# A recommendation tower on one core: gathers, transposes, pair products and layer 0 at earlier places in a group, half of W1 loaded later

**Trace summary.** The page is one execution under the profiler, slowest core; times in us unless marked ns, Lnnn a source line. Parts: engine busy times, 40 slices in busy tenths (PEclk is TensorE's granted clock), DMA queues, the critical chain, the costliest instruction groups (busy, mean ns, idle before and its releaser), DMA issues.

```text
span 739.2 us, 10349 instructions
## 1 busy us (share of the span) xinstructions
PE 661.5 (89%) x2890; PEld 493.3 (67%) x2890; DVE 510.1 (69%) x1325; ACT 460.4 (62%) x1607; POOL 448.5 (61%) x439
## 2 busy tenths in 40 slices
PE   1978989898998998989899898989989899898997
PEld 0765857575696665757588575756659767575777
DVE  4576877787745777869772686778775568696880
ACT  3344958676645675849474485766754658494981
POOL 6875775858545485858663477585855448553440
PEclk9999999999999999999999999999999999999999
DMA  6437311304040050404122022040504005040000
GB/s 210 121 98 241 110 39 45 89 20 113 4 126 7 2 131 3 129 6 106 30 65 65 7 61 74 19 114 3 131 4 127 7 2 128 7 124 8 1 1 1
DMA packets 45968, 47.64 MB, mean 64 GB/s; under 512 B 17687, under 2 KB 30214, under 8 KB 45783
## 3 DMA queue, kind: packets, MB, share of 16 engines
q1 hardware_dynamic: 39135, 42.56, 20.9%
q0 software_dynamic: 5664, 1.38, 2.5%
q10 hardware_dynamic: 1111, 3.05, 1.3%
HBM read 40.40 MB, written 5.24 MB: 62 GB/s over the span
## 4 chain that ended last, share of the span: by engine, by line
PE 75%; DVE 12%; ACT 6%; DMA 3%; issue 3%; SPq 1%; POOL 1%; ACTq 0%; DVEq 0%
PE ring L578 16%; PE ring L576 16%; PE ring L577 16%; PE cur_ps L615 12%; DVE z L472 6%; DVE prod L493 6%; PE aux L631 5%; ACT prod L348 4%; PE aux L625 4%; PE aux L643 1%; PE aux L594 1%; PE aux L648 1%; DMA eg<-tables,idx 1%; DMA x_by_field<-eg 1%; ACT s_sb L376 1%
## 5 line engine op out<-in xcount | busy, mean ns | idle before, releaser
L348 ACT ACTIVATE prod<-ring,xr 128x128 f32<-128x128 f32 x1472 | 415.4, 375 | 200.4 <-PE ring L578 192.1
L493 DVE SCALAR_TENSOR_TENSOR prod<-ring,xr,prod 128x128 f32<-128x128 f32 x1024 | 286.2, 343 | 184.8 <-PE ring L578 166.8
L576 PE MATMUL ring<-w1hi,chi 128*128 128x512 f32 (+1 forms) x640 | 310.3, 485 | 0.9 <-DVE clo L479 0.9
L578 PE MATMUL ring<-w1hi,clo 128*128 128x512 f32 (+1 forms) x640 | 250.5, 391 | 0.0
L577 PE MATMUL ring<-w1lo,chi 128*128 128x512 f32 (+1 forms) x640 | 250.3, 391 | 0.0
L303 POOL DMA_INDIRECT eg<-tables,idx x177 | 189.9, 1073 | 48.1 <-issue 46.2
L576 PEld LDWEIGHTS ring<-w1hi,chi 128*128 128x128 f32 x640 | 121.2, 189 | 52.3 <-issue 24.5
L577 PEld LDWEIGHTS ring<-w1lo,chi 128*128 128x128 f32 x640 | 121.6, 190 | 50.4 <-issue 24.8
L315 POOL TENSOR_TENSOR prod<-prod 128x512 f32<-128x512 f32 x64 | 94.9, 1483 | 94.3 <-DVE prod L493 92.1
L615 PE MATMUL cur_ps<-z,w_sb 120*128 120x512 f32 x210 | 112.4, 617 | 43.8 <-DVE z L472 43.4
L578 PEld LDWEIGHTS ring<-w1hi,clo 128*128 128x128 f32 x640 | 120.9, 189 | 25.9
(11 more groups left out here) (61 smaller groups left out, 225.9 us busy)
## 6 DMA issues: line engine op xcount, KB each, us to landing
z<-x_by_field SPq DMA_DIRECT2D x105, 240.0 KB, 5.6
a<-x_by_field SPq DMA_DIRECT2D x15, 240.0 KB
x_by_field<-eg SPq DMA_DIRECT2D x30, 110.0 KB
eg<-tables,idx POOLq DMA_INDIRECT x177, 2.6
w_sb<-w SPq DMA_DIRECT2D x1, 2496.0 KB, 9.5
xbd<-xr SPq DMA_DIRECT2D x128, 10.0 KB, 1.8
s_sb<-w ACTq DMA_DIRECT2D x3, 640.0 KB, 9.5
x_by_field<-eg SPq DMA_DIRECT2D x15, 100.0 KB
```

The lines of the kernel that those rows point to most:

```text
L348: ins = nc.scalar.activation(prod[:, t % 2, FQ * k + i, :], bank(t, q)[:, i * H:(i + 1) * H], ACT.Copy, scale=xr[:, g % 2, n, f:f + 1])
L493: ins = nc.vector.scalar_tensor_tensor(out=v, in0=bank(t, q)[:, i * H:(i + 1) * H], scalar=xr[:, g % 2, n, f:f + 1], in1=v, op0=ALU.mult, ...
L576: nc.tensor.matmul(o, chi[:, g % 2, c], w1hi[:, w], start=True, stop=False)
L578: nc.tensor.matmul(o, clo[:, g % 2, c], w1hi[:, w], start=False, stop=True).then_inc(t_ready, 1)
```

**Timings so far.**

| what | before |
|---|---|
| time, median of 3 runs | 741.29 us (740.25 to 741.81) |
| the profiled execution | 741.2 us, span 739.2 us |
| TensorE (PE) busy | 661.5 us, 89% |
| VectorE (DVE) busy | 510.1 us, 69% |
| ScalarE (ACT) busy | 460.4 us, 62% |
| GpSimd (POOL) busy | 448.5 us, 61% |
| granted TensorE clock, mean | 0.995 |
| chain that ended last | PE 75%, DVE 12%, ACT 6%, DMA 3%, issue 3% |

**Reference program.**

```python
B, F0, D = (256, 39, 16)          # b is 512 here
x0 = inputs                       # (b, 39, 16), gathered rows
xk = inputs
for W in (f0, f1, f2):
    z = jnp.einsum('bfd,bgd->bfgd', x0, xk).reshape(b, f * g, d)
    cur = jnp.einsum('bpd,pm->bmd', z, W)
    outs.append(cur)
    xk = cur
result = jnp.sum(jnp.concatenate(outs, axis=1), axis=-1)      # sums over d
...
h = jnp.concatenate([result, dense_ctx], axis=1)              # 384 + 16
h = jnp.maximum(h @ W_top1 + b_top1, 0.0)                     # 512
h = jnp.maximum(h @ W_top2 + b_top2, 0.0)                     # 256
y = h @ W_top3
```

**Change tried.** The places inside a group change, with places of their own for the first group (`*_0`), whose own data arrive late. Transposes go from quad 20 to 12, layer 0 from quads 25 to 34 to quads 20 to 29, and the pair products from VectorE's quads 9 to 12 to 6 to 9. In a turn, layer 2 and the dense layers move one to three quads later. The gathers shift by one tile: the first three of a group are issued in the last tile of the group three ahead of it, and the rest in the next three tiles (before: in the four tiles of the group two ahead). Parts 2 and 3 of W1 are loaded on the sync queue behind the first half group's reads of x, and split after the first half group's layer 0. The matmuls that are run ahead of the data go from 20 in one piece to 14, 8 and 8. At the end VectorE makes the last tile's sums and half of the ReLUs, and the second dense layer takes each quarter of its input as it comes.

```diff
-Z_AFTER = (9, 10, 11, 12)
-R_AT, R_OUT_AFTER = 20, 13
-L0_AT = (25, 27, 28, 30, 31, 33, 34)
-CHI_AFTER, CLO_AFTER, SUM_AFTER = 21, 14, 15
-
-HALF_Z_AFTER = (0, 1, 2, 3)
-HALF_R_AT, HALF_R_OUT_AFTER = 8, 5
-HALF_L0_AT = (7, 8, 9, 10, 11, 12, 13)
+Z_AFTER = (6, 7, 8, 9)
+R_AT, R_OUT_AFTER = 12, 7
+L0_AT = (20, 22, 23, 25, 26, 28, 29)
+CHI_AFTER, CLO_AFTER, SUM_AFTER = 18, 12, 14
+L2_AT, Z2_AFTER = 14, 8
+H1_AT, H1_AFTER = 17, 10
+H2_AT, H2_AFTER = 24, 14
+Y_AT, Y_AFTER = 31, 19
+
+HALF_Z_AFTER = (1, 2, 3, 4)
+HALF_R_AT, HALF_R_OUT_AFTER = 9, 6
+HALF_L0_AT = (8, 10, 11, 12, 13, 14, 15)
 HALF_CHI_AFTER, HALF_CLO_AFTER = 9, 6
-L2_AT, Z2_AFTER = 13, 7
-H1_AT, H1_AFTER = 16, 9
-H2_AT, H2_AFTER = 24, 14
-Y_AT, Y_AFTER = 28, 17
-GATHERS = (range(0, 3), range(3, 6), range(6, 9), range(9, SLOTS))
+Z_AFTER_0 = (9, 10, 11, 12)
+R_AT_0, R_OUT_AFTER_0 = 23, 14
+L0_AT_0 = (27, 29, 30, 32, 33, 35, 36)
+CHI_AFTER_0, CLO_AFTER_0, SUM_AFTER_0 = 21, 14, 15
 W1_PARTS = [(0, 10), (10, 20), (20, 30), (30, 39)]
-WARM = 20
+WARM = (14, 8, 8)
...
+def gathers(t):
+
+    g, n = divmod(t, GT)
+    if g == 0:
+        some = ((2, range(0, 4)), (2, range(4, 8)), (2, range(8, SLOTS)), (3, range(0, 3)))[n]
+    else:
+        some = ((g + 2, range(3, 6)), (g + 2, range(6, 9)), (g + 2, range(9, SLOTS)), (g + 3, range(0, 3)))[n]
+    return some
...
+        def w1_load(queue, i):
+            lo, hi = W1_PARTS[i]
+            queue.dma_start(w1_stage[:, lo * H:hi * H], w1[:, lo * H:hi * H]).then_inc(w1_in[i], 16)
...
             for h in range(2):
+                if h:
+                    for i in (2, 3):
+                        w1_load(sp, i)
                 lo, hi = h * HC, (h + 1) * HC
                 sp.wait_ge(half_gathered[h], HSLOTS * 16)
...
             for t in range(NT):
                 early_sums(t)
-                if t // GT + 2 < NG:
-                    gather(t // GT + 2, GATHERS[t % GT])
-                last_sums(t)
+                if gathers(t)[0] < NG:
+                    gather(*gathers(t))
+                if t < NT - 1:
+                    last_sums(t)
...
-            for i, (lo, hi) in enumerate(W1_PARTS):
-                act.dma_start(w1_stage[:, lo * H:hi * H], w1[:, lo * H:hi * H]).then_inc(w1_in[i], 16)
-            for i, (lo, hi) in enumerate(W1_PARTS):
+            def w1hi_out(i):
+                lo, hi = W1_PARTS[i]
                 act.wait_ge(w1_in[i], 16)
                 nc.scalar.activation(w1hi[:, lo * H:hi * H], w1_stage[:, lo * H:hi * H], ACT.Copy).then_inc(w1hi_done, 1)
+
+            act.wait_ge(idx_in, 16)
+            for i in (0, 1):
+                w1_load(act, i)
+            for i in (0, 1):
+                w1hi_out(i)
...
             r_half_out(0)
             chi_out(0, 0)
+            for i in (2, 3):
+                w1hi_out(i)
             act.wait_ge(w0_done, 1)
...
-            for n in range(HID1 // P):
+            for n in range(0, HID1 // P, 2):
                 act.wait_ge(tail_h1_mm, n + 1)
-                nc.scalar.activation(h1t[:, n, :], ring[:, n, 0:P], ACT.Relu, bias=b1_sb[:, n:n + 1]).then_inc(tail_h1_out, 1)
...
+                nc.scalar.activation(h1t[:, n, :], ring[:, n, 0:P], ACT.Relu, bias=b1_sb[:, n:n + 1]).then_inc(tail_h1_act, 1)
...
+            def last_tile_sum():
+
+                u = (NT - 1) % 2
+                v = prod[:, u, :, :]
+                dve.wait_ge(joined, NT)
+                nc.vector.tensor_tensor(v[:, 0:2, :], v[:, 0:2, :], v[:, 2:4, :], ALU.add).then_inc(last_sum, 1)
+                dve.wait_ge(last_sum, 1)
+                dve.wait_ge(aux_mm, AUX["S", NT - 3] + 1)
+                nc.vector.tensor_tensor(cur1[:, u, :], v[:, 0, :], v[:, 1, :], ALU.add).then_inc(last_sum, 1)
+
+            def relu(out, ps, bias, done):
+                nc.vector.tensor_scalar(out, ps, bias, 0.0, op0=ALU.add, op1=ALU.max).then_inc(done, 1)
...
+            w1lo_out(0)
             dve.wait_ge(w0_in, 32)
             nc.vector.tensor_tensor(w0_sb[:, :], w0a_st, w0b_st, ALU.add).then_inc(w0_done, 1)
-            for i in range(len(W1_PARTS) - 1):
-                w1lo_out(i)
+            w1lo_out(1)
             for c in range(len(PAIRS)):
                 half_products(0, c)
-            w1lo_out(len(W1_PARTS) - 1)
             clo_out(0, 0)
+            for i in (2, 3):
+                w1lo_out(i)
...
                         for c in range(len(PAIRS)):
-                            if at == Z_AFTER[c]:
+                            if at == (Z_AFTER if g else Z_AFTER_0)[c]:
                                 pair_products(g + 1, c)
...
+            last_tile_sum()
+            for n in range(1, HID1 // P, 2):
+                dve.wait_ge(tail_h1_mm, n + 1)
+                relu(h1t[:, n, :], ring[:, n, 0:P], b1_sb[:, n:n + 1], tail_h1_dve)
...
+            def warm(n):
+                for _ in range(n):
+                    nc.tensor.matmul(ring[:, 0, :], w1hi[:, 0:P], w1hi[:, 0:512], start=True, stop=True)
+
+            pe.wait_ge(w1hi_done, 1)
+            warm(WARM[0])
             pe.wait_ge(half_gathered[0], HSLOTS * 16)
-            for _ in range(WARM):
-                nc.tensor.matmul(ring[:, 0, :], w1hi[:, 0:P], w1hi[:, 0:512], start=True, stop=True)
+            warm(WARM[1])
+            pe.wait_ge(half_out[0], COPIES * 16)
+            warm(WARM[2])
...
                         for j in range(NJ):
-                            if at == L0_AT[j]:
+                            if at == (L0_AT if g else L0_AT_0)[j]:
                                 contract0(g + 1, j)
...
-            pe.wait_ge(tail_h1_out, HID1 // P)
-            for m in range(HID2 // P):
-                hidden2(ring[:, HID1 // P + m, 0:P], m).then_inc(tail_h1_mm, 1)
-            pe.wait_ge(tail_h1_out, (HID1 + HID2) // P)
+            for k in range(HID1 // P):
+                pe.wait_ge((tail_h1_act, tail_h1_dve)[k % 2], k // 2 + 1)
+                for m in range(HID2 // P):
+                    ins = hidden2(ring[:, HID1 // P + m, 0:P], m, (k,))
+                    if k == HID1 // P - 1:
+                        ins.then_inc(tail_h1_mm, 1)
```

More of the change, by code:

```diff
@@ L98, in aux_order @@
         for at in range(n * NQ, (n + 1) * NQ):
-            if at == R_AT and g + 1 < NG:
+            if at == (R_AT if g else R_AT_0) and g + 1 < NG:
                 order.append(("R", g + 1))
@@ L198, in build @@
         tail_h1_mm = sem("tail_h1_mm")
-        tail_h1_out = sem("tail_h1_out")
+        tail_h1_act = sem("tail_h1_act")
+        tail_h1_dve = sem("tail_h1_dve")
+        last_sum = sem("last_sum")
         tail_mm = sem("tail_mm")
@@ L397, in y_copy @@
                 nc.scalar.activation(y_sb[:, turn * P:(turn + 1) * P], aux[0:1, 0:P], ACT.Copy).then_inc(aux_out, 1)
-            act.wait_ge(idx_in, 16)
-            for i, (lo, hi) in enumerate(W1_PARTS):
-                act.dma_start(w1_stage[:, lo * H:hi * H], w1[:, lo * H:hi * H]).then_inc(w1_in[i], 16)
-            for i, (lo, hi) in enumerate(W1_PARTS):
+            def w1hi_out(i):
+                lo, hi = W1_PARTS[i]
                 act.wait_ge(w1_in[i], 16)
                 nc.scalar.activation(w1hi[:, lo * H:hi * H], w1_stage[:, lo * H:hi * H], ACT.Copy).then_inc(w1hi_done, 1)
+            act.wait_ge(idx_in, 16)
[3 more added lines that the diff above has]
+                w1hi_out(i)
             act.wait_ge(half_out[0], COPIES * 16)
@@ L426, in _ @@
                     if g + 1 < NG:
-                        if at == R_OUT_AFTER:
+                        if at == (R_OUT_AFTER if g else R_OUT_AFTER_0):
                             r_out(g + 1)
-                        if at == CHI_AFTER:
+                        if at == (CHI_AFTER if g else CHI_AFTER_0):
                             chi_out(g + 1)
@@ L446, in _ @@
             nc.scalar.activation(z2t[:, :], aux[:, 0:P], ACT.Copy).then_inc(tail_out, 1)
-            for n in range(HID1 // P):
+            for n in range(0, HID1 // P, 2):
                 act.wait_ge(tail_h1_mm, n + 1)
-                nc.scalar.activation(h1t[:, n, :], ring[:, n, 0:P], ACT.Relu, bias=b1_sb[:, n:n + 1]).then_inc(tail_h1_out, 1)
-            for n in range(HID2 // P):
-                act.wait_ge(tail_h1_mm, HID1 // P + n + 1)
-                nc.scalar.activation(h2t[:, n, :], ring[:, HID1 // P + n, 0:P], ACT.Relu, bias=b2_sb[:, n:n + 1]).then_inc(tail_h1_out, 1)
+                nc.scalar.activation(h1t[:, n, :], ring[:, n, 0:P], ACT.Relu, bias=b1_sb[:, n:n + 1]).then_inc(tail_h1_act, 1)
+            act.wait_ge(tail_h1_mm, HID1 // P + 1)
+            nc.scalar.activation(h2t[:, 0, :], ring[:, HID1 // P, 0:P], ACT.Relu, bias=b2_sb[:, 0:1]).then_inc(tail_h1_act, 1)
             act.wait_ge(tail_mm, 2)
@@ L542, in _ @@
                         for c in range(len(PAIRS)):
-                            if at == Z_AFTER[c]:
+                            if at == (Z_AFTER if g else Z_AFTER_0)[c]:
                                 pair_products(g + 1, c)
-                        if at == CLO_AFTER:
```

(38 more changed lines are left out.)

**Estimate beforehand.** The prediction took TensorE to bound the kernel, busy for 89% of the span. Its terms, 39 + 3.3 + 3 + 1.5 + 1.5 = 48 us, taken from 741.3 gave 693 us, range 684 to 704.

**After the run.** New time over old: 0.9156, so faster.

The kernel takes 679.17 us (median of 4 runs, 676.36 to 679.76) against 741.35 us: ratio 0.9156, 95% interval 0.9129 to 0.9183, 62.2 us less. The prediction was 693 us, 684 to 704: the direction was right, the gain was 14 us larger.

A forecast was written before the change was run, and what follows sets the result against it.

The forecast's parts named there:

- Nine tenths of 43.4 us, so 39: Layer 0 of the next group waiting for VectorE's pair products: a lead of about four quads removes 39 us.
- About 3 us at the transposes: The one 4.5 us wait for group 1's x shrinks by about 3, its transpose coming three quads later.
- The output copy, 3.3 us: The output copy no longer stands ahead of the next L625 (layer-2 contraction): 3.3 us saved.
- the end, 1.5 us: At the end, four ReLUs split over two engines and last sums off GpSimd: about 1.5 us saved.
- A gain of 1.5 us at the start: At the start, half of W1 out of the way of the first x: 1.5 us saved.
- The rival, 763 us: GpSimd lags, x's stores stay, 14 groups wait 5 us at transposes: costs 70 against 48; slower given 0.03.
- 48 forecast: Total gain over the whole kernel: 39 + 3.3 + 3 + 1.5 + 1.5 = 48 us.

**Why the prediction fell short.**

**The main cause.** TensorE bounds this kernel, and it stopped 42 times for pair products that VectorE finished too late. The products' lead over the layer-0 matmuls that read them removed that. With layer 0 alone moved two quads later in the old kernel, one line, the time fell from 741.74 to 689.56 us, 52.2 of the 62.2 us that the whole change gave; about 47 of them were won at layer 0, and most of the other 5 at the waits for the output copy, which shrank with it. With products and layer 0 alone put back in the changed kernel, it rose by 50.3 us.

**Nine tenths of 43.4 us, so 39, from layer 0's wait for the products: mis-sized, it was 55.** This is the step that failed: the prediction priced the wait by its listed idle. First, all of the stalls went, not nine tenths: a lead of four quads covered every product. Second, the listed wait is less than the stall costs. It counts from the end of the last matmul to the start of the next, but in a stream matmuls overlap. Start to start, a layer-0 pair and its neighbours took 2.97 us in the stall shown and 1.32 us without one, 1.65 us where the trace lists 1.42. Over the old trace the 42 stalls list 43.8 us (1.04 each) and cost 55.5 (1.32 each). Both runs agree: with the places put back, the pairs cost 50.6 us more for 41.9 listed, and with layer 0 alone moved later, 46.8 less for 41.2 fewer listed. The Trainium skill says in "TensorE: Matmul & The Clock Gate", section "Step-by-step: what each phase is for", that in a stream the drain of one matmul is hidden under the filling of the next, so that only an isolated one pays it. The trace agrees: matmuls shown for 0.39 us (with an end that the profile models) start 0.23 us apart, and 0.16 us is lost at each stall. The other 0.1 us, at the restart, is read from the trace without a known reason.

**The clock was only a small part of that.** The mean granted clock of the old kernel was 0.995. Behind one of the 42 stalls, 1.9 us long, it fell:

```profile
455.00:460.00 5.00, 4.49 (x9) 2.54 (x10) 1.88 (x6) 0.00 (x0) 4.20 (x4) 0.66 0.08 9
```

(stretch, length, busy time and count of PE, PEld, DVE, ACT and POOL, granted clock, DMA share, GB/s). By the spacing of the matmuls there, that is about 1.4 of the 55.5 us; behind the other 41 the clock stayed at 1.0. Waits of 1.9 to 3.1 us at the transposes, as the changed kernel has them with the gathers put back, were another matter: at eight of fourteen the clock fell to the lower level of 1.2 GHz, and the matmuls started 0.43 us apart.

**About 3 us at the transposes: 7.7.** The single wait of 4.5 us for group 1's x fell to 2.1, only in part as argued: its transposes came 6.3 us later, of which the three quads are about 2.1 and the later and slower start the rest, and x itself landed 3.8 us later. Left out were 14 short waits for the copy of an earlier contraction out of the same PSUM bank: 2.7 us listed, and 0.34 us each start to start, about 0.5 for three of them, 5.2 in all. They are gone at the transposes' new place, more than two quads behind that contraction; no run moved the transposes alone.

**The output copy, 3.3 us, and the end, 1.5 us: about right.** No wait for the copy is listed any more, and the stretch behind the last contraction in the loop went from 21.95 to 20.71 us, 1.2 less. Both are read from the traces; no run changed them alone.

**A gain of 1.5 us at the start: wrong in sign.** The first layer-1 matmul came 2.5 us later. Half of W1 no longer ran ahead of x, but beside its reads: those that layer 0 waited for took 7.0 us to land instead of 4.4. ScalarE and VectorE then split that half between the first layer 0 and the first products. In the same stretch TensorE idled 3 us before the first transposes, and its granted clock was 0.50 from 24 to 32 us, with matmuls of layer 0 starting 0.43 us apart instead of 0.22. With 24 instead of 8 matmuls run meanwhile the kernel took 676.9 us, not clearly less than 679.2; with W1 loaded and split at its old places as well, 672.9 us, the first layer-1 matmul 3.4 us earlier. So W1's new place cost 4.0 us beside those 24 matmuls; its loads, its splits and the clock that rose with their return were not separated, and the old place with 8 matmuls was not run.

**The rival, 763 us, that x would come 5 us too late for the earlier transposes in each of 14 groups: not in this kernel.** The earlier gathers did cover the move: x was stored about 10 us sooner in a group's time, and no group behind group 1 waits for it. An estimate of what was to spare is 7.6 us: the read of x issued at 267.8 us lands at about 271.7, if it takes the 3.8 us of group 1's, and the transposes start at 279.3. With the gathers alone put back the rival's condition held, and the changed kernel took 725.4 us, 46 more, with 14 waits of 2.5 us; that is still 16 us less than the old kernel, so the rival's price was too high. The lead itself needs no earlier gathers: layer 0 two quads later in the old kernel gave its 52.2 us with the old ones.

Adding up: 48 forecast, plus 16 at layer 0, plus 4.7 at the transposes, less 4 at the start, makes the 64.7 us between the two profiled spans (62.2 between the medians). Two misses of opposite sign, at the transposes and at the start, nearly cancel, so that the miss is layer 0's.

**What to carry to other kernels.**

Where one engine bounds the kernel and waits often for a few tenths to two microseconds, price each stall from start to start, against the same sequence without one; the idle column was too low here, 44 of 55 us. Then look for the smallest change of order that gives the producer its own latency as a lead: one line of places was worth five sixths of the whole change. A load moved "behind" the critical one can still run beside it: here the reads of x took 7.0 us to land beside half of W1, and 4.4 with W1 ahead of them.

**What was not expected of the hardware.**

A stall of TensorE of up to 1.9 us cost about a quarter of a microsecond over its listed idle (42 stalls, 55.5 us against 43.8, of which about 1.4 us at a lower clock behind one of them).

Which waits lower the clock did not follow from their length alone. In the run with the gathers put back, a wait of 2.55 us was followed by matmuls that started 0.43 us apart, and one of 2.82 us by matmuls 0.23 us apart; the clock fell at eight of fourteen waits, the shortest 1.86 us long. What else decides it is not shown here. The Trainium skill says in "TensorE: Matmul & The Clock Gate", section "HAM oscillation — how this bites in real kernels", that waits in a loop can drop the clock each time round. That run shows it for eight of fourteen rounds, with a mean granted clock of 0.976 against 0.990 in the changed kernel.
